# Layer 0's node pass split between the edge pass and the pass over the sums

## The edit

Layer 0's node pass is removed. The lone rows of layer 0 are computed for all 50,000 nodes beside its edge pass, in a turned form: x is transposed, the first norm runs on the transposed tile (mean by a matrix, variance by a matrix of 1/128, 1/sqrt as exp(-0.5 ln v) on ScalarE), and a second product turns it back. In this pass three transposes share one PSUM bank, and the products of an edge step have two banks instead of four. After the softmax a new pass makes the running sums, updates each edge's target row with them, stores the rows in edge order (`y_rows`) and scatters the last row of each target; a small pass then mends targets that run over partitions. Layer 1's edge pass is called with `spread=True`. The table `agg` is still filled with zeros beside layer 0's edge pass.

```diff
+def pipeline(eng, total, unroll, stages, beside=(), middle=()):
+
+
+    every = [(1, 0, stages)]
+    for n, (rate, of) in enumerate(beside):
+        for s in range(rate):
+            every.append((rate, s, of))
+            if n == 0 and s == 0:
+                every.append((1, 0, middle))
...
+            ps_s = self.ps(c2, pre + "ps_s", [128, G, 128])
+            ps_d = ps_s if l == 0 else self.ps(c2, pre + "ps_d", [128, G, 128])
+            ps_h = [self.ps(c2, pre + f"ps_h{k}", [128, 512]) for k in range(2 if l < 2 else 4)]
...
+                        if l == 1:
+                            st.sent(sp, spooled, 32)
+                            sp.sem_inc(freed_y, 1)
...
                 def spool(sp, st):
-                    st.arrived(sp, got, n_got)
+                    if spread:
+                        st.ready(sp, spread_to, G)
+                        sp.sem_inc(freed_y, 1)
+                    else:
+                        st.arrived(sp, got, n_got)
                     load_rows(sp, xd_rows[:, bass.ds(first(st), G), :], xd[:, st.slot(XR)], spooled[st.slot(XR)])
...
+                    elif l in (0, 3):
+                        pipeline(sp, ESTEPS, EU, [*stages, (2, lambda st: spool(sp, st))],
                                  [(2, [(0, lambda st: lone.load(sp, st)), (6, lambda st: lone.store(sp, st))])])
...
+                    def turn_s(st):
+                        st.arrived(pe, got, n_got)
+                        if st.has(1):
+                            pe.wait_ge(lone.ev, st.j * 2)
+                        for k in range(G):
+                            i = nc.tensor.transpose(ps_s[:, k, 0:P], xs[:, st.slot(XR), k, :], ident[0:P, 0:P])
+                        i.then_inc(tr_s, 1)
+
+                    def turn_d(st):
+                        pe.wait_ge(lone.ev, st.j * 2 + 1)
+                        for k in range(G):
+                            i = nc.tensor.transpose(ps_d[:, k, 0:P], xd[:, st.slot(XR), k, :], ident[0:P, 0:P])
+                        i.then_inc(tr_d, 1)
...
+                    if l == 0:
+                        pipeline(pe, ESTEPS, EU, [(0, turn_s)], [(2, [
+                            (3, lambda st: lone.rows(pe, st)), (1, lambda st: lone.center(pe, st)), (0, lambda st: lone.turn(pe, st)),
+                            (1, lambda st: lone.core.var(pe, st))])], [(0, turn_d), (1, products)])
+                    elif l in (1, 3):
...
+                        beside = [(2, [(4, lambda st: lone.core.ln.root(act, st)), (1, lambda st: lone.core.square(act, st)),
+                                       (2, lambda st: lone.core.log(act, st)), (4, lambda st: lone.scale(act, st))])]
                     if l in (1, 3):
                         beside = [(2, [(0, lambda st: lone.evac(act, st))] + [(1, lambda st: lone.hold(act, st))] * (l == 3) +
                                    [(2, lambda st: lone.ln.root(act, st)), (4, lambda st: lone.scale(act, st))])]
-                    pipeline(act, ESTEPS, EU, [(0, evac), (1, use)], beside)
+                    if l == 0:
+                        pipeline(act, ESTEPS, EU, [(0, evac)], beside, [(1, use)])
...
+                        beside = [(2, [(4, lambda st: lone.evac(dve, st)), (8, lambda st: lone.core.ln.negated(dve, st)),
+                                       (7, lambda st: lone.core.stats(dve, st)), (6, lambda st: lone.core.norm(dve, st)),
+                                       (7, lambda st: lone.core.ln.aggregate(dve, st))])]
...
+                    pipeline(dve, ESTEPS, EU, stages, beside, [(2, evac), (3, use0)] if l == 0 else ())
...
+            if l == 0:
+                self.recycle()
+                self.attention_update(keep, S, F)
+            else:
+                self.message_pass(l, keep, S, F, H, self.agg, D)
...
+                    pipeline(sp, ESTEPS, EU, [(0, load), (4, spool), (9, keep_rows)])
...
+                    pipeline(pe, ESTEPS, EU, [(7, rows), (5, lambda st: up.center(pe, st)), (4, turn_x), (4, turn_f),
+                                              (5, lambda st: up.core.var(pe, st))])
...
+                    pipeline(act, ESTEPS, EU, [(8, lambda st: up.core.ln.root(act, st)), (5, lambda st: up.core.square(act, st)),
+                                               (4, lambda st: up.evac_x(act, st)), (4, lambda st: up.evac_f(act, st)),
+                                               (6, lambda st: up.core.log(act, st)), (8, scale)])
...
+                    pipeline(dve, ESTEPS, EU, [(8, lambda st: up.core.ln.negated(dve, st)), (8, columns), (3, add), (2, make),
+                                               (7, lambda st: up.core.stats(dve, st)), (1, weigh),
+                                               (7, lambda st: up.core.ln.aggregate(dve, st)), (0, invert),
+                                               (6, lambda st: up.core.norm(dve, st))])
...
+                    pipeline(pool, ESTEPS, EU, [(0, lambda st: self.scatter(pool, st, pcols, up.o, self.x[1], put, copied, go, [(up.core.ln.scaled, 1)]))])
...
-            self.edge_pass(1, keep)
+            self.edge_pass(1, keep, spread=True)
...
-    def nodes_simple(self):
...
-            self.nodes_simple()
...
+        if self.by_log:
+            to = self.rs if self.mask is None else self.r0
+            if st.has(LR):
+                st.freed(act, self.scaled, LR)
+                st.freed(act, self.offset, LR)
+            self.b.nc.scalar.activation(self.sd[:, slot], self.mv[:, slot, :, 1], ACT.Ln, bias=self.b.eps[0:P]).then_inc(self.rooted, 1)
+            st.ready(act, self.rooted)
+            self.b.nc.scalar.activation(to[:, slot], self.sd[:, slot], ACT.Exp, scale=-0.5).then_inc(self.inverted, 1)
+            return
...
+    def square(self, act, st):
+        st.ready(act, self.centered)
+        st.freed(act, self.varied, 1)
+        self.b.nc.scalar.activation(self.sq[:], self.ps_c[st.slot(self.ring)][:], ACT.Square, bias=self.b.cb[:, 0:1]).then_inc(self.squared, 1)
+
+    def var(self, pe, st):
+        st.ready(pe, self.squared)
+        st.freed(pe, self.logged, 1)
+        self.b.nc.tensor.matmul(self.ps_v[:], self.b.avg[:], self.sq[:], start=True, stop=True).then_inc(self.varied, 1)
+
+    def log(self, act, st):
+        st.ready(act, self.varied)
+        st.freed(act, self.normed, 1)
+        self.b.nc.scalar.activation(self.rl[:], self.ps_v[:], ACT.Ln, bias=self.b.eps[:]).then_inc(self.logged, 1)
+        st.ready(act, self.logged)
+        self.b.nc.scalar.activation(self.rl[:], self.rl[:], ACT.Exp, scale=-0.5).then_inc(self.rooted, 1)
+
+    def norm(self, dve, st):
+        slot = st.slot(self.ring)
+        st.ready(dve, self.rooted)
+        st.freed(dve, self.rowed, self.ring)
+        self.b.nc.vector.scalar_tensor_tensor(out=self.n1[:, slot], in0=self.ps_c[slot][:], scalar=self.b.cb[:, 0:1], in1=self.rl[:],
+                                              op0=ALU.add, op1=ALU.mult).then_inc(self.normed, 1)
+
+    def rows(self, pe, st, x):
+        mm, kw, slot = self.b.nc.tensor.matmul, dict(skip_group_check=True), st.slot(self.ring)
+        to = self.ps_u[slot]
+        st.freed(pe, self.ln.scaled, self.ring)
+        mm(to[0:P], self.b.ident_b[:], x, start=True, stop=False, **kw)
+        st.ready(pe, self.normed)
+        for k in range(self.g):
+            i = mm(to[0:P, k, :], self.n1[:, slot, k, :], self.b.gdiag[:], start=False, stop=(k == self.g - 1), **kw)
+        i.then_inc(self.rowed, 1)
+
...
+    def turn(self, pe, st):
+        st.arrived(pe, self.got, 32)
+        pe.wait_ge(self.ev_d if st.q % 2 else self.ev_s, st.i * (st.unroll // 2) + st.q // 2 + 1)
+        for k in range(G):
+            i = self.b.nc.tensor.transpose(self.ps_t[:, k, 0:P], self.x[0:P, st.slot(self.XN), k, :], self.b.ident[0:P, 0:P])
+        i.then_inc(self.turned, 1)
+
+    def evac(self, dve, st):
+        st.ready(dve, self.turned)
+        st.freed(dve, self.core.centered, 2)
+        self.b.nc.vector.tensor_copy(self.xT[:, st.slot(2)], self.ps_t[:, :, 0:P]).then_inc(self.ev, 1)
+
+    def center(self, pe, st):
+        st.ready(pe, self.ev)
+        st.freed(pe, self.core.normed, 2)
+        self.b.nc.tensor.matmul(self.core.ps_c[st.slot(2)][:], self.b.cmat[:], self.xT[:, st.slot(2)],
+                                start=True, stop=True).then_inc(self.core.centered, 1)
...
+    def center(self, pe, st):
+        mm, slot = self.b.nc.tensor.matmul, st.slot(self.ring)
+        st.freed(pe, self.core.normed, self.ring)
+        st.ready(pe, self.ev_x)
+        mm(self.core.ps_c[slot][:], self.b.cmat[:], self.xT[:, slot], start=True, stop=False)
+        st.ready(pe, self.ev_f)
+        mm(self.core.ps_c[slot][:], self.b.wc0[:], self.fT[:, slot], start=False, stop=True).then_inc(self.core.centered, 1)
...
```

More of the change, by code:

```diff
@@ L120, in pipeline @@
         for r in range(unroll):
[L121 to L126, removed]
+            for rate, s, of in every:
+                for lag, fn in of:
```

(144 more changed lines are left out.)

250 lines of the change are left out of this document (135 added, 115 removed).

## The program it belongs to

```python
def _L0_gnn_ref(x, edge_index, ...):
    h_src, h_dst = (x @ W_src).reshape(N, H, D), (x @ W_dst).reshape(N, H, D)
    e = leaky_relu(h_src[src] + h_dst[dst], 0.2)
    s = einsum('ehd,hd->eh', e, attn)
    alpha = softmax of s over the edges of one target
    out = segment_sum(h_src[src] * alpha, dst) @ W_out + b_out + x
    return (out - mean(out)) * rsqrt(var(out) + 1e-5) * gamma + beta
def _L1_gnn_ref(x, edge_index, edge_attr, ...):
    m = sigmoid(Bx[row] + Cx[col] + edge_attr @ WE + bE) * Ax[row]
    return relu(segment_sum(m, col) + x @ Wres + bres)
x = _layernorm(x + _L0_gnn_ref(x, ...))
x = _layernorm(x + _L1_gnn_ref(x, ...))
```

## Where the time went without the edit

| | us |
|---|---|
| median of three runs | 5328.84 (5322.69 to 5332.19) |
| the profiled execution | 5329.02, span 5327.0 |
| busy in the span: PE, DVE, ACT, POOL | 3559.3, 3210.4, 2330.0, 3841.2 |

### Profiler output for the unedited kernel

How to read it: one execution, slowest core, us unless ns; L and a number is a source line. 1 busy time by engine, 2 the same in 40 slices (tenths; PEclk the granted TensorE clock), 3 DMA queues, 4 the chain that set the end, 5 groups by cost and what they waited for, 6 DMA issues and landing times. The chain is left out here.

```text
span 5327.0 us, 84934 instructions
## 1 busy us (share of the span) xinstructions
PE 3559.3 (67%) x17859; PEld 2583.2 (48%) x17859; DVE 3210.4 (60%) x13500; ACT 2330.0 (44%) x5969; POOL 3841.2 (72%) x3233
## 2 busy tenths in 40 slices
PE   4555400266579998664883006999999599993997
PEld 3444300144457776443662004777777366662443
DVE  2233354398845554763666435998999455657876
ACT  1111100176757776431221003888888466662222
POOL 6787667688877785776663775888888577770655
PEclk7666655688889998776997557999999788886998
DMA  2333211366556665652220113333231355551332
GB/s 73 86 85 85 64 24 31 85 175 171 154 144 171 169 171 153 173 154 65 71 69 21 30 31 82 86 89 85 82 92 55 88 150 149 151 148 47 93 87 67
DMA packets 369596, 533.85 MB, mean 100 GB/s; under 512 B 170433, under 2 KB 187998, under 8 KB 369203
## 3 DMA queue, kind: packets, MB, share of 16 engines
q1 hardware_dynamic: 189744, 400.56, 25.8%
q0 software_dynamic: 176880, 128.30, 10.6%
q10 hardware_dynamic: 2578, 1.19, 0.1%
HBM read 298.38 MB, written 244.72 MB: 102 GB/s over the span
## 5 line engine op out<-in xcount | busy, mean ns | idle before, releaser
L692 POOL DMA_INDIRECT e_xs<-x_after,e_ixs x600 | 727.8, 1213 | 283.8 <-issue 158.3
L498 POOL DMA_INDIRECT agg<-m_ro,m_pcols x400 | 482.4, 1206 | 244.8 <-DVE m_pcols L488 124.5
L692 POOL DMA_INDIRECT e_xd<-x_after,e_ixd x400 | 485.5, 1214 | 122.0 <-issue 116.5
L769 ACT COPY e_xsT<-e_ps_s 128x500 f32<-128x500 f32 x200 | 113.6, 568 | 908.2 <-PE e_ps_s L707 904.0
L847 DVE COPY e_xdT<-e_ps_d 128x500 f32<-128x500 f32 x200 | 135.2, 676 | 569.5 <-PE e_ps_d L713 568.7
L498 POOL DMA_INDIRECT out_x<-m_u_o,m_pcols x200 | 239.7, 1198 | 275.8 <-issue 177.7
L513 PE MATMUL c_ps<-m_ro,carry_f 125*125 125x128 f32 x4 | 1.5, 485 | 649.9 <-PEq L1036 649.9
L707 PE MATMUL e_ps_s<-ident,e_xs 125*128 125x125 f32 x800 | 166.8, 347 | 379.6 <-DMA e_xd<-in_x,e_ixd 225.5
L1734 PE MATMUL n_ps_v<-n_w,n_hid 128*125 128x128 f32 x3200 | 377.5, 277 | 11.8 <-DVE n_v L1833 7.9
L1734 PEld LDWEIGHTS n_ps_v<-n_w,n_hid 128*125 128x125 f32 x3200 | 358.5, 188 | 29.0 <-DVE n_v L1833 9.3
L1727 PE MATMUL n_ps_f<-n_hT,n_w 128*128 128x500 f32 x800 | 354.0, 586 | 0.0
(11 more groups left out here) (347 smaller groups left out, 11522.3 us busy)
## 6 DMA issues: line engine op xcount, KB each, us to landing
n_s<-agg SPq DMA_DIRECT2D x100, 448.0 KB
x_after<-n_o SPq DMA_DIRECT2D x100, 448.0 KB
e_lone_x<-x_after SPq DMA_DIRECT2D x200, 224.0 KB
agg<-e_zero SPq DMA_DIRECT2D x50, 448.0 KB
n_x<-in_x SPq DMA_DIRECT2D x50, 448.0 KB
xd_rows<-e_xd SPq DMA_DIRECT2D x100, 224.0 KB
x_after<-e_lone_o SPq DMA_DIRECT2D x100, 224.0 KB
m_x<-xd_rows SPq DMA_DIRECT2D x100, 224.0 KB
```

The lines of the kernel that those rows point to most:

```text
L498: self.nc.gpsimd.indirect_dma_start(dst, bass.IndirectOffsetOnAxis(cols[:, slot, k:k + 1], 0), ro[:, slot, k, :], None, bounds_check=N_NOD ...
L692: nc.gpsimd.indirect_dma_start(rows[:, slot, k, :], None, x_in, bass.IndirectOffsetOnAxis(ix[:, slot, k:k + 1], 0)).then_inc(got[slot], 16)
L769: A.copy(xsT[:, st.slot(ER)], ps_s[:, :, 0:P]).then_inc(ev_s, 1)
```

## On the chip

The kernel now needs 10.5% more time.

The kernel after takes 5885.32 us (median; 5874.82 to 5892.15) against 5327.93 us before in the same session: a ratio of 1.1045, 95% interval 1.1025 to 1.1065. It is slower by some 557 us. The profiled execution spans 5885.5 us against 5327.0.

What follows compares the result with a forecast made beforehand. Layer 0's edge and message passes were taken as bound by GpSimd, with the node pass wholly on the path. Terms of -460, +45, +60 and -30 us sum to -385: 4945 us, 8 times in 10 between 4810 and 5070.

Steps and rivals of the forecast that it cites:

- the node pass lies whole on the path and goes: Layer 0's node pass shares no time with the edge and message passes; removing it gives -460 us.
- layer 0's edge pass costs only +45 us: Layer 0's edge pass: the added work just fits in the shadow of the gathers; waits cost +45 us.
- ScalarE needs about 10 us of a 12.1 us step: Layer 0's edge pass: 1.6 us of its own plus two node steps' work, about 10 us in all.
- rival: Layer 0: Ln and Exp in different tables, 8 loads an edge step, time near 5550 us; chance of slower 0.08.
- a ring from `center`: Layer 0's edge pass: ring from center over square to variance costs waits, with the shared transpose bank +45 us.
- the update over the sums costs +60 us: Layer 0's update resembles layer 1's; with its mending pass about 365 us against 306, +60 us.
- layer 1 gains 30 us from half its gathers: Layer 1's edge pass loses half its gathers; GpSimd's relief gives only about -30 us.
- TensorE's load, which the prediction held against a large gain: Layer 1's edge pass: PE is already 92% busy, 561 of 610 us, so fewer gathers help little.

## Afterwards

### Why the prediction was wrong

Forecast were 4945 us, faster; measured 5885. The main cause of the outcome is the table loads of ScalarE: with Ln replaced by Exp in layer 0's two inverse roots, so that no table is switched there and nothing else changes in number or shape, the kernel takes 5202.4 us, 683 us less and 2.3% faster than before. The change is slower by 557 us because 604 loads of 1.283 us came with it.

- That the node pass lies whole on the path and goes: right. The part from the first scatter to layer 1 fell from 787.5 to 682.4 us with the loads, and to 466.3 without.
- That layer 0's edge pass costs only +45 us, because ScalarE needs about 10 us of a 12.1 us step: this step failed first. The work was sized well, 9.6 us a step, but the sum had no table load in it, and 10.3 us of loads came on top: a step took 23.9 us. The prediction named this case as its rival, at 5550 us, and gave slower 8 in 100. The trace of before has a load at every switch between Sigmoid and square root in layer 1, two a step; nothing in it said that Ln and Exp share a table, and the sum took that they do. The trace after has a load ahead of each Ln and of each Exp, every time. The Trainium skill, in "ScalarE: Activation LUTs" (Table sets: the hidden batching unit), says that one set holds both exp and ln, so that ln followed by exp needs one load. By that rule these loads would vanish, and the time would be about the 5202 us of the run without loads (an estimate). The trace, with its 604 loads, differs from the page here, and the trace decides. The same page of the Trainium skill (What ACT_TABLE_LOAD costs) gives about 1283 ns for a load, which the trace has too, and about 1380 ns more for a drain. The trace has 2.7 us of idle time in all ahead of 151 loads, and the next instruction starts 0.01 us behind a load, so no drain of that length shows.
- That an engine's sum of work tells whether it fits a step, with the +45 us for waits at the shared transpose bank and in a ring from `center` (the product that takes off the mean) over square to variance: this failed too, and in the rival as well, which put 20 us on a step. A step of the edge pass has two halves with a node step each, and chains of waits through both engines hold it. In the second half the chain is square, Ln, Exp and scale on ScalarE, then `rows` (the product that turns the tile back) and `center` on TensorE, then the next square, with no overlap. Both loads of the wide root, on the turned tile, lie on it, and those of the small root, behind the second norm, beside it. In the first half only the wide Ln's load lies on the chain, and the small root holds the next square back by about 1.3 us. With the loads of one root alone left in, those of the wide root cost 593 us and those of the small one 145, at equal number. The second half took 11.47 us against 6.22 without loads: 2.7 us more on ScalarE and 2.6 more on TensorE, whose granted clock over the middle of the pass was 0.79 against 1.00 and whose same three products took 5.41 us against 2.84. The loads were thus paid about twice there. Without any load the stretch up to the first scatter still cost +155 us, where +45 was forecast. Of these, 91 us are in the gathers, at 14.3 us a step in the middle of the pass rather than 12.1: the chain's waits stand in that trace, but no run took the chain away, so that it alone sets the 14.3 us is not shown. The other 64 us lie between the last gather and the first scatter, where the edge pass runs out and the update runs in (124.2 us against 59.8), for which the sum had no term.
- That the update over the sums costs +60 us, which with the node pass gone would leave some 387 us from the first scatter to layer 1's first gather: it was 682.4, and 466.3 without loads. The chain of the second half runs in it too, with one node step in place of two: 13.65 us from square to square, 9.59 without loads. (The 306 us that the prediction gave the scatters of before were about 301, from 692.5 us on; it matters little.)
- That layer 1 gains 30 us from half its gathers: wrong in sign. It lost 48 us, and with its target rows gathered again, all else as in the kernel after, it went back from 1028.1 to 984.5 us and the kernel to 5832.3. TensorE's load, which the prediction held against a large gain, was there (574 us busy of 630). The wait of VectorE for the stored rows, 80 us of 400, was not in the sum; why those rows come late was not tested.

Had the loads not been there, the forecast would still have been 257 us too low: about 110 up to the first scatter, 79 from there to layer 1 and 74 in layer 1, less some 5 in the rest, which was a little shorter. The direction would have been right, the time outside the range of 4810 to 5070 us.

### What to carry to other kernels

Before a function is added to ScalarE inside a loop, count the table loads of the order in which the functions come, and take the case that no table holds both unless a trace shows it; Ln and Exp in turn cost a load each time here. Price a load by where it stands: 302 loads, most of them on a chain that runs through ScalarE and TensorE in turn, cost 593 us, more than their own 387, as TensorE ran at a lower clock besides; 302 that stood mostly in waits cost 145. An engine's sum of work fits a step only if no chain of waits goes round through it and other engines; the order of stages in in-order programs alone can make one, and moving one stage made this kernel 156 us slower with the loads and 363 without.

### What the runs showed of the hardware that was not expected

TensorE's granted clock was lower where ScalarE made TensorE wait: 1.00 over the middle of layer 0's edge pass without loads, where TensorE was busy 498 of 600 us, and 0.79 with them, where it was busy 678 of 1000. It takes no load for that: without loads, but with scale moved ahead of square and log, it was 0.86 (598 of 900 us). Within one step of the kernel after the same `rows` product took 1.02 us at 611.08, right behind a run of products, and 2.07 us at 621.09, behind a wait; the granted clock was 1.00 from 611 to 614 us and 0.52 from 621 to 626.5, near the upper and the lower of the two levels, 2.4 and 1.2 GHz.

A table load of 1.283 us stood close between its neighbours: 0.02 us behind the square that ended at 615.73, and 0.01 us ahead of the Ln at 617.04.
